# Turning a half's sum back ahead of the step's edge messages on TensorE

**Trace summary.** One profiled execution on the slowest core, in us unless ns is written; L12 is line 12 of the kernel. 1 busy time (PEld: TensorE's weight loads), 2 busy tenths in 40 slices (PEclk: granted clock), 3 DMA queues, 4 the chain that ended last, 5 costly groups with the idle time before them and its releaser, 6 DMA issues.

```text
span 886.7 us, 31125 instructions
## 1 busy us (share of the span) xinstructions
PE 858.3 (97%) x8293; PEld 763.1 (86%) x8293; DVE 728.7 (82%) x3043; ACT 436.9 (49%) x936; POOL 648.6 (73%) x604
## 2 busy tenths in 40 slices
PE   6799999999999999999999999999999999999985
PEld 6678889898898898988989889889898898988974
DVE  7338888888888888888888888888888888888875
ACT  1334554554545555455455454555545545545455
POOL 6777777777777777777777777777777777777400
PEclk9699999999999999999999999999999999999998
DMA  4488889998899998988989898898899999988862
GB/s 99 107 205 214 217 225 234 225 226 223 233 212 230 235 216 229 234 217 223 232 226 227 221 235 221 219 235 214 231 233 217 226 233 223 229 222 234 207 163 63
DMA packets 384846, 188.79 MB, mean 213 GB/s; under 512 B 186393, under 2 KB 368898, under 8 KB 384817
## 3 DMA queue, kind: packets, MB, share of 16 engines
q1 hardware_dynamic: 150333, 78.72, 37.8%
q10 hardware_dynamic: 215668, 90.44, 37.0%
q0 software_dynamic: 18816, 19.31, 10.0%
HBM read 136.58 MB, written 51.75 MB: 212 GB/s over the span
## 4 chain that ended last, share of the span: by engine, by line
PE 94%; DVE 2%; issue 1%; ACT 1%; ACTq 0%; DMA 0%; SPq 0%; DVEq 0%
PE ps_nh L831 21%; PE ps_msg L805 11%; PE ps_nh L797 11%; PE ps_msg L778 10%; PE ps_s L729 7%; PE ps_eh L746 5%; PE ps_new L814 5%; PE ps_node L787 5%; PE ps_eh L766 3%; PE ps_er L738 3%; PE ps_er L708 3%; PE ps_eh L760 2%; PE ps_s L760 2%; PE ps_eh L748 1%; PE ps_eh L747 1%
## 5 line engine op out<-in xcount | busy, mean ns | idle before, releaser
L604 POOL DMA_INDIRECT sender<-in_x,gather_ids x196 | 247.9, 1265 | 59.8 <-issue 59.8
L600 POOL DMA_INDIRECT edge_recv<-in_x,gather_ids x196 | 198.2, 1011 | 64.7 <-issue 59.1
L609 POOL DMA_INDIRECT edge_recv<-in_x,gather_ids x196 | 200.5, 1023 | 59.7 <-issue 58.5
L1028 ACT ACTIVATE nhid<-ps_nh,bn_c 128x512 f32<-128x512 f32 x196 | 135.3, 690 | 174.7 <-PE ps_nh L831 127.7
L831 PE MATMUL ps_nh<-onehot,windows 128*128 128x128 f32 x1568 | 217.2, 282 | 0.0
L831 PEld LDWEIGHTS ps_nh<-onehot,windows 128*128 128x128 f32 x1568 | 190.1, 192 | 16.7 <-issue 16.6
L1349 DVE SCALAR_TENSOR_TENSOR sum_t<-ps_msg,bn_c,node_t 128x512 f32<-128x512 f32 x98 | 73.6, 751 | 66.0 <-PE ps_msg L805 65.9
L1355 DVE BATCH_NORM_STATS2 stats<-ps_new 128x6 f32<-128x64 f32 x784 | 112.2, 216 | 3.8 <-PE ps_new L814 3.8
L797 PEld LDWEIGHTS ps_nh<-node_t,wn_xx 64*128 64x128 f32 x1568 | 95.5, 188 | 22.6 <-issue 19.2
L797 PE MATMUL ps_nh<-node_t,wn_xx 64*128 64x128 f32 x1568 | 109.1, 279 | 4.8 <-ACT nhid L1028 4.8
L778 PE MATMUL ps_msg<-we2n,ehid 128*128 128x128 f32 x784 | 107.6, 281 | 0.7 <-ACT ehid L993 0.7
(11 more groups left out here) (135 smaller groups left out, 1336.7 us busy)
## 6 DMA issues: line engine op xcount, KB each, us to landing
windows<-messages SPq DMA_DIRECT2D x784, 65.0 KB
messages<-rec ACTq DMA_DIRECT2D x97, 260.0 KB
xt<-in_x ACTq DMA_DIRECT2D x195, 128.0 KB
out<-res ACTq DMA_DIRECT2D x97, 256.0 KB
xwin<-in_x SPq DMA_DIRECT2D x196, 96.0 KB
edge_recv<-in_edge_attr ACTq DMA_DIRECT2D x97, 128.0 KB
edge_recv<-in_x,gather_ids POOLq DMA_INDIRECT x392
rel_b<-rels SPq DMA_DIRECT2D x49, 128.0 KB
```

Source lines behind the costliest of these rows:

```text
L600: pool.indirect_dma_start(out=edge_recv[:, s, u, D:2 * D], out_offset=None, in_=x, in_offset=bass.IndirectOffsetOnAxis(ap=gather_ids[:, s, ...
L604: pool.indirect_dma_start(out=sender[:, s, u * D:(u + 1) * D], out_offset=None, in_=x, in_offset=bass.IndirectOffsetOnAxis(ap=gather_ids[: ...
L609: pool.indirect_dma_start(out=edge_recv[:, s, u, D:2 * D], out_offset=None, in_=x, in_offset=bass.IndirectOffsetOnAxis(ap=gather_ids[:, s, ...
L1028: act.activation(nhid[:, w, :], ps_nh2[w][:, :], ACT.Relu, bias=bn1_c[:, 0:1]).then_inc(n_relu, 1)
```

**Starting point.**

| what | before |
|---|---|
| median of 3 runs | 891.23 us (889.62 to 891.47) |
| profiled execution, its span | 888.42 us, 886.7 us |
| PE busy | 858.3 us (97%) |
| DVE busy | 728.7 us (82%) |
| ACT busy | 436.9 us (49%) |
| POOL busy | 648.6 us (73%) |
| share of PE in the chain that ended last | 94% |

**Computes.**

```python
edge_in = concatenate([edges, nodes[receivers], nodes[senders]], axis=-1)
h = relu(edge_in @ We1 + be1)
new_edges = h @ We2 + be2
agg = segment_sum(new_edges, receivers, num_segments=100000)
node_in = concatenate([agg, nodes], axis=-1)
h2 = relu(node_in @ Wn1 + bn1)
new_nodes = h2 @ Wn2 + bn2
x = layernorm(x + new_nodes)
```

**Change tried.** In each step of the fast path TensorE's `turn_back` of half h - 1 now stands ahead of `message_edges` of the step's edges; before, it stood behind. Nothing else is changed; no instruction is added or left out.

```diff
@@ -878,12 +878,12 @@
                             if 2 * i + s == 3:
                                 stay_warm(ps_new, 20)
                             turn_group(i + s, 1 - s)
+                        if has_half(i, s, -1):
+                            turn_back(h - 1, half_is(i, s, 1))
                         if edges_too:
                             if has_half(i, s, -1):
                                 pe.wait_ge(n_summed, h)
                             message_edges(i, s)
-                        if has_half(i, s, -1):
-                            turn_back(h - 1, half_is(i, s, 1))
```

**Forecast.** TensorE, 97% busy, was taken to bound the kernel. A wait of 0.15 us in some 47 passes adds 7 us, with nothing taken off, giving 898.0 us, range 891.5 to 903.5 us.

**After the run.** The edit cost 0.68% of the run time.

| what | before | after |
|---|---|---|
| median | 890.42 us (889.17 to 891.47, 4 runs) | 895.79 us (895.45 to 896.11, 4 runs) |
| ratio, 95% interval | | 1.0068 (1.005 to 1.0085) |
| span of the profiled execution | 886.7 us | 894.1 us |
| PE busy | 858.3 us | 866.5 us |
| DVE busy | 728.7 us | 727.9 us |

The kernel became slower by 5.4 us between the medians; the ratio, 1.0068, is 0.7%. The ratios are those on record with their intervals; they are not quotients of the medians, and differ from these by up to 0.0008.)

What follows compares the result with a forecast made beforehand.

Steps and rivals of the forecast that it cites:

- `make_rec` of the s = 1 step starts 0.44 us later: VectorE, s = 1 step: turning back ahead of the messages moves the start of `make_rec` from 408.13 to about 408.57.
- 0.18 to 0.26 us reach the sum of the s = 0 step: VectorE's next sum: 0.18 us idle time leaves 0.26 us of the 0.44 us delay, about 0.18 if two instructions overlap.
- the s = 0 step's delay is absorbed: VectorE: idle time ahead of the other half's sum, about 1.1 us, takes up the delay from the s = 0 step.
- TensorE has a little slack behind the sum: Sum's end 414.75 to next TensorE stage 414.87: hardly any slack, so TensorE waits about 0.15 us (0.05 to 0.25) a pass.
- nothing is taken off: TensorE: both stages stand behind the same `n_summed`, so the swap removes no wait; no gain offsets the added 7 us.
- strongest way to the other side: Hidden cost of the sum's end ahead of the messages, better met by turning back: 0.05 us per half, about 887 us; chance faster 0.09.
- The path that the forecast named: Later s = 1 messages delay `make_rec`, then VectorE's next sum, so TensorE waits about 0.15 us in every pass.

Runs made afterwards that it cites:

- the lighter step alone: Kernel before, TensorE's old order, with only two small VectorE instructions of the s = 0 step moved behind its sum: 887.43 us beside 889.61 us, ratio 0.9972.

**Why the prediction was right, and where its terms were off.**

A pass has two steps, s = 0 and s = 1. In each, TensorE adds windows times one-hots (the one-hot stage; here its second half is meant), and then takes VectorE's sum, ahead of which it neither makes the messages nor turns the sum back; `make_rec` is VectorE's adding of the bias to the messages.

The main cause: with the messages behind the turning back in the s = 1 step, VectorE's `make_rec` of that step starts about 0.4 us later. VectorE has only 0.18 us of idle time to take this up in the s = 0 step that follows, so its sum there comes 0.21 us late, and TensorE, which bounds the kernel, waits that long for it in each pass. With the new order in the s = 1 steps alone the kernel took 895.3 us beside 889.2 us (ratio 1.0067), as much as with the whole change (1.0068); in the s = 0 steps alone it took 888.8 us (0.9992).

- That the time would rise, by 7 us, to 898.0 us: it rose by 5.4 us, to 895.79 us, inside the forecast range and 2.2 us under the forecast. Of these 0.8 us are the median of before, which was 891.23 us when the forecast was made and 890.42 us beside the change.
- That `make_rec` of the s = 1 step starts 0.44 us later: from the new nodes' first matmul to `make_rec` it was 408.13 - 404.99 = 3.14 us before and 410.98 - 407.43 = 3.55 us after, so 0.41 us later.
- That of it 0.18 to 0.26 us reach the sum of the s = 0 step: that sum starts 1.36 us behind the new nodes' first matmul (415.26 to 416.62) in place of 1.15 us, 0.21 us later.
- That the s = 0 step's delay is absorbed: it is; with the swap there alone the idle time ahead of the s = 1 sum fell from 1.10 to 0.66 us and nothing was lost.
- That TensorE has a little slack behind the sum, so that 0.15 us a pass are left of it: this term was mis-sized. From the first weight load of the one-hot stage to that of the next stage it is 0.92 us before (413.88 to 414.80) and 1.14 us after (416.28 to 417.42), so the wait is 0.22 us, as large as the sum's delay. There was no slack: the weight load behind the sum starts 0.05 us after the sum's end before (414.75 to 414.80) as after (417.37 to 417.42). The 0.12 us that the forecast read as slack run to the first matmul, which there started 0.07 us after its weights' load.
- That nothing is taken off: this term, too, was wrong, by the traces. Where the new order stood without a late sum, the stretch from the one-hots to the next step's first stage shrank by 0.02 to 0.03 us: in the s = 1 step from 2.35 us (406.02 to 408.37) to 2.33 us (408.45 to 410.78), and with the swap in the s = 0 step alone, there from 2.27 us to 2.24 us (413.58 to 415.82). Pass by pass it is 0.029 us with the s = 0 step swapped, and 0.056 us (16.940 to 16.884 us) with both swapped and VectorE given room. The forecast named a gain of this kind as its strongest way to the other side, with 0.05 us a half; about 0.03 us a half is what the traces show, and what makes it is open. The timed runs can't tell it from nothing (0.9977 to 1.0007 with the s = 0 step swapped), so it is read from single traces.

The rows of the weight loads from which the wait is read, before:

```profile
413.88 0.97 PEld L831 LDWEIGHTS ps_nh<-onehot,windows 128*128 128x128 f32 x8 [0.17 <-issue]
414.80 0.97 PEld L778 LDWEIGHTS ps_msg<-we2n,ehid 128*128 128x128 f32 x8
```

After:

```profile
416.28 0.97 PEld L831 LDWEIGHTS ps_nh<-onehot,windows 128*128 128x128 f32 x8 [0.17 <-issue]
417.42 0.42 PEld L814 LDWEIGHTS ps_new<-ident,sum_t 128*128 128x128 f32 x4 [0.17 <-DVE sum_t L1349]
```

In a pass the terms add up: the new order takes off 0.062 us where the sum is in time (16.946 to 16.884 us, with two small VectorE instructions moved behind the sum), and the late sum costs 0.180 us (16.884 to 17.064 us), a little less than the wait itself. The rest is the loss, 0.118 us.

The path that the forecast named is the one that the runs show, but its number came close in part by luck: of its two mis-sized terms, a wait taken too small and a gain taken as none, one partly cancels the other.

The counter-test is that the loss goes when VectorE is given room: with two small instructions moved behind its s = 0 sum, the kernel with the new order took 885.6 us beside 889.2 us (0.9967). Those two moves alone, in the old order, gave 887.4 us beside 889.6 us (0.9972), so the order costs nothing once VectorE has room. A delay put on VectorE alone, in the old order, made the kernel slower, 892.3 us beside 889.2 us, by 0.28% (0.12 to 0.44%). What the two moves themselves gain over the kernel before stays open: the pass length shows 0.3 us of the 2.2 us.

The Trainium skill, page "Trainium Architecture — The Big Picture", section "Inside one NeuronCore", says that each engine has its own stream of instructions and that they meet only through semaphores. The traces agree, as VectorE keeps its own order: in the s = 1 step the turning back starts 1.00 us behind the one-hot stage (408.45 to 409.45) in place of 1.91 us (406.02 to 407.93), yet the statistics that need it, which VectorE reaches only after `make_rec`, start 4.31 us behind the new nodes' first matmul (407.43 to 411.74) in place of 3.90 us (404.99 to 408.89). The turned sum came 0.9 us sooner and was used 0.4 us later.

The Trainium skill, page "Perfetto Trace Analysis", section "Tensor Engine Instruction (MATMUL, LD_WEIGHTS)", says that the end of a matmul in a profile is estimated from the instruction's size and a delay of the memory that it reads. This case's trace fits that: PE shows as 100% busy from 100 to 800 us after the change, though TensorE waits in each pass. Only the weight loads list these waits, as 6.3 us of idle time in 39 waits, 0.16 us each.

**What to carry to other kernels.**

When two stages of the bounding engine stand behind the same wait and the engine that takes their results has little room, put first the one whose result it takes first in its own program order. Here the other order cost 0.7% where VectorE had 0.18 us of room, and nothing (0.9992) where it had 1.10 us. Look for slack step by step: the mean idle time ahead of VectorE's sum was 0.64 us, but one step had 1.10 us and the other 0.18 us, and the smaller one decided. If the order must be the other one, move small work of the late engine behind its deadline first.

**What the runs showed that was not expected.**

- TensorE followed VectorE's sum with no slack at all in the kernel before, though no view of the loop listed a wait: a sum 0.08 us later made a pass 0.088 us longer. This holds even in the s = 1 step, where VectorE idles for 1.10 us ahead of the sum: the sum ends at 406.88 and the next weight load starts at 406.94. So the new nodes, the sum and that load form one chain, and a VectorE that comes free sooner can't shorten it where the sum waits for the new nodes. This fits the pass of 16.940 us with the lighter step alone.
- Four small copies back to back on VectorE cost 0.30 us, 0.075 us each, though the profile gives a copy of that size (the receivers' note) as 0.17 us long, and from the note's start to that of the statistics behind it were 0.11 us (408.78 to 408.89).
- Moving two instructions of 0.17 us each behind the sum, with the order of TensorE as before, made the kernel 0.28% faster (0.19 to 0.38%) with the pass length nearly unchanged; the cause was not found. With that move made, the new order had a pass 0.056 us shorter than the old one: the change that lost 5.4 us saves time in the loop, by the traces, once VectorE has room.
